# The softmax shift's row of the query tile, written by DMA instead of TensorE and ScalarE

### What is the reference?

```python
q = concat([(c_q @ W_UQ + b_UQ), (c_q @ W_QR + b_QR)])      # per head; c_q = h @ W_DQ + b_DQ
k = concat([(c_kv @ W_UK + b_UK), (h @ W_KR + b_KR)])       # c_kv = h @ W_DKV + b_DKV
attn = softmax(q @ k.T / sqrt(160))
x = layernorm(h + concat_heads(attn @ v) @ W_O + b_O)
x = layernorm(x + (silu(x @ wg.T) * (x @ wu.T)) @ wd.T)
```

### What was edited?

For heads 1 to 7 the two matmuls and the copy are gone. SyncE waits for the head's two shifts and issues two DMAs, each of which takes one column of 128 partitions (4 bytes each) and writes it as 128 consecutive elements of `q_hm`'s row 64. Head 0 keeps the matmuls and the copy. The identity is no longer halved, and the constant in `k_lo1` is -0.5 in place of -1.0, so the product is the same. The first scores of a head wait for the DMAs' semaphore in place of the copy's; the waits that had protected the PSUM tile `misc` through the copy now name the readers themselves.

```diff
+            def shift_row(hd):
+
+                sp.wait_ge(shift_ok, (hd + 1) * TT)
+                for t in range(TT):
+                    n = hd * TT + t
+                    sp.dma_start(q_hm[FEAT:FEAT + 1, n * P:(n + 1) * P].bitcast(F32),
+                                 shift[:, n:n + 1].bitcast(F32)).then_inc(row_dma[hd % 2], 16)
+
+            for hd in range(1, HEADS):
+                shift_row(hd)
...
-            nc.scalar.mul(ident_r[:, :], ident[:, :], 0.5).then_inc(ident_ok, 1)
+            nc.scalar.copy(ident_r[:, :], ident[:, :]).then_inc(ident_ok, 1)
...
-                if s == ROW_STEP and hd + 1 < HEADS:
-                    shift_row(hd + 1)
...
-            nc.vector.memset(k_lo1[FEAT:FEAT + 1, :].bitcast(F32), -1.0).then_inc(filled, 1)
+            nc.vector.memset(k_lo1[FEAT:FEAT + 1, :].bitcast(F32), -0.5).then_inc(filled, 1)
...
-                    pe.wait_ge(row_in, hd + 1)
+                    if hd:
+                        pe.wait_ge(row_dma[hd % 2], (hd + 1) // 2 * TT * 16)
+                    else:
+                        pe.wait_ge(row_in, 1)
...
-                if s == ROW_STEP and hd + 1 < HEADS:
-
-                    if hd < 2:
-                        pe.wait_ge(qlo_ok, hd + Q_EARLY)
-                    if hd > 1:
-                        pe.wait_ge(added, (hd - 1) * TT)
-                    rows(hd + 1)
...
-                    pe.wait_ge(row_in, hd + 2)
-
+                    pe.wait_ge(qlo_ok, hd + Q_EARLY)
+                    if hd > 1:
+                        pe.wait_ge(added, (hd - 1) * TT)
...
-                    pe.wait_ge(row_in, hd + 1)
+                    if hd > 2:
+                        pe.wait_ge(added, (hd - 2) * TT)
```

More of the change, by code:

```diff
@@ L187, in attention_ffn @@
         mx_ok, shift_ok, row_ok, row_in = (sem(n) for n in ("mx_ok", "shift_ok", "row_ok", "row_in"))
+        row_dma = [sem(f"row_dma{n}") for n in range(2)]
         score_ok, pf_ok, pv_ok = sem("score_ok"), sem("pf_ok"), sem("pv_ok")
```

### Where does the old version spend its time?

The page is one execution under the profiler, slowest core; times in us unless marked ns, Lnnn a source line. Parts: engine busy times, 40 slices in busy tenths (PEclk is TensorE's granted clock), DMA queues, the critical chain, the costliest instruction groups (busy, mean ns, idle before and its releaser), DMA issues.

```text
span 111.6 us, 2289 instructions; the slowest of 8 cores (110.3 to 111.6 us)
## 1 busy us (share of the span) xinstructions
PE 103.4 (93%) x847; PEld 71.5 (64%) x847; DVE 68.1 (61%) x159; ACT 56.3 (50%) x88; POOL 66.6 (60%) x77
## 2 busy tenths in 40 slices
PE   6989999999999999999999999999999999986920
PEld 2344457875957768594967768596676886542920
DVE  5203789479498484897698496767827014755442
ACT  3245493763456474365457456545735855921400
POOL 2028359549897766767679875967667697002020
PEclk9999999999999999999999999999999999999995
DMA  2899810010000000000000000000000000000001
GB/s 61 157 343 297 286 36 0 5 32 0 0 0 6 0 0 0 9 0 3 3 0 0 6 0 0 0 6 0 0 6 0 0 0 0 6 0 0 0 3 47
DMA packets 2095, 3.66 MB, mean 33 GB/s; under 512 B 257, under 2 KB 1123, under 8 KB 2084
## 3 DMA queue, kind: packets, MB, share of 16 engines
q1 hardware_dynamic: 1896, 3.21, 9.4%
q10 hardware_dynamic: 188, 0.30, 1.3%
HBM read 3.14 MB, written 0.13 MB: 29 GB/s over the span
## 4 chain that ended last, share of the span: by engine, by line
PE 79%; issue 7%; DMA 5%; DVE 4%; POOLq 1%; POOL 1%; SPq 0%; ACT 0%; DVEq 0%
PE score L708 16%; PE mscore L676 15%; PE ctx_ps L722 14%; PE score L709 14%; PE ctx_ps L717 7%; DMA xT_sb<-in_xT 5%; PE score L629 3%; PE misc L768 3%; DVE mx_part L446 2%; PE ctx_ps L650 2%; PE misc L636 2%; PE misc L683 1%; PE score L643 1%; POOLq L82 1%; POOL rstd L341 1%
## 5 line engine op out<-in xcount | busy, mean ns | idle before, releaser
L446 DVE TENSOR_REDUCE mx_part<-mscore 128x1 f32<-128x512 f32 x64 | 41.1, 684 | 18.5 <-PE mscore L676 18.1
L322 POOL TENSOR_TENSOR p_half<-p_f 128x512 f32<-128x512 f32 x30 | 39.7, 1324 | 15.0 <-ACT p_f L414 10.8
L414 ACT ACTIVATE p_f<-score 128x1024 f32<-128x1024 f32 x32 | 32.8, 1026 | 16.6 <-PE score L709 16.6
L708 PE MATMUL score<-q_hl,k_hi 128*128 128x256 f32 x128 | 34.0, 297 | 0.0
L709 PE MATMUL score<-q_hm,k_lo 65*128 65x256 f32 x128 | 32.2, 283 | 0.0
L708 PEld LDWEIGHTS score<-q_hl,k_hi 128*128 128x128 f32 x128 | 24.3, 190 | 3.7 <-issue 2.5
L709 PEld LDWEIGHTS score<-q_hm,k_lo 65*128 65x128 f32 x128 | 24.3, 190 | 0.4
L676 PE MATMUL mscore<-k_hi,q_hh 128*128 128x512 f32 x64 | 23.6, 427 | 0.5
L717 PE MATMUL ctx_ps<-p_f,vals 128*32 128x256 f32 x256 | 24.1, 384 | 0.0
L722 PE MATMUL ctx_ps<-p_half,ones 128*1 128x256 f32 x64 | 16.4, 378 | 0.0
L676 PEld LDWEIGHTS mscore<-k_hi,q_hh 128*128 128x128 f32 x64 | 10.9, 190 | 5.5 <-issue 4.4
(11 more groups left out here) (109 smaller groups left out, 106.8 us busy)
## 6 DMA issues: line engine op xcount, KB each, us to landing
xT_sb<-in_xT SPq DMA_DIRECT2D x4, 256.0 KB, 6.5
vw_sb<-in_vw SPq DMA_DIRECT2D x1, 900.0 KB, 9.1
wint<-in_ffw SPq DMA_DIRECT2D x1, 576.0 KB, 11.2
qw_sb<-in_qw ACTq DMA_DIRECT2D x1, 264.0 KB, 3.2
resid<-in_x SPq DMA_DIRECT2D x1, 128.0 KB, 9.7
out<-resid SPq DMA_DIRECT2D x2, 64.0 KB, 1.6
wq_parts<-wq_lo SPq DMA_DIRECT2D x1, 82.5 KB
latw_sb<-in_latw SPq DMA_DIRECT2D x1, 81.5 KB, 3.0
```

What stands on the lines that cost most here:

```text
L322: nc.gpsimd.tensor_tensor(p_half[g % 4][:, :], p_f[g % NP][:, 0:2 * T], p_f[g % NP][:, 2 * T:4 * T], ALU.add).then_inc(half_ok, 1)
L414: nc.scalar.activation(p_f[g % NP][:, :], score[g % 2][:, :], ACT.Exp, scale=SCALE).then_inc(pf_ok, 1)
L446: nc.vector.reduce_max(mx_part[:, hd * TT + t, c:c + 1], bank(4 + n % 2), AX.X).then_inc(piece_max, 1)
L708: nc.tensor.matmul(o, k_hi2[:, kt], q_hl[:, head_cols(hd)], start=True, stop=False)
```

### How fast was the old version?

| what | value |
|---|---|
| time, median of 3 | 113.36 us (113.16 to 113.39) |
| profiled execution | 113.41 us; span of the slowest core 111.6 us |
| spans of the 8 cores | 110.3 to 111.6 us, granted clock 0.987 to 0.999 |
| TensorE matmul busy | 103.4 us, 93% |
| VectorE / ScalarE / GpSimd busy | 61% / 50% / 60% |
| head period in the loop | about 9.75 us (shifts at 55.57 and at 65.32 us) |

### What was expected?

TensorE was taken to bound the kernel: 113.36 us less 0.84 us for seven matmul pairs, with no wait for the DMAs, gives about 112.5 us; forecast 112.6 us, as some gap may stay idle, range 112.0 to 114.8 us.

### Did it help?

Change in run time: +3.6%.

The changed kernel takes 117.25 us (median of 4, 117.10 to 117.84) against 113.30 us for the kernel before beside it: ratio 1.0359, 95% interval 1.0335 to 1.0384. The profiled execution took 117.1 us, with a span of 115.3 us on its slowest core, core 1; the cores now lie between 111.3 and 115.3 us, where they had lain between 110.3 and 111.6 us.

A forecast was written before the change was run, and what follows sets the result against it.

The forecast's parts named there:

- TensorE bounds the loop, ScalarE's copy brings nothing: Loop's chain of waits: nearly all matmuls, row matmuls 1% of span; the 0.36 us copies leaving ScalarE bring nothing more.
- Seven pairs of matmuls give 0.84 us: TensorE ahead of a head's scores: each removed row matmul pair takes 0.12 us, seven pairs 0.84 us.
- The row is complete 0.6 us before the scores: DMAs issued at about 56.1 and 56.5 us, row complete at about 58.1 us, 0.6 us early; nothing waits.
- One head stands for all seven: Lead from shifts to scores, 2.7 us, read from one head's stretch; saving and lateness counted seven times.
- Nothing else moves at that time: Unstated assumption while the row DMAs move: landing priced from the end stores, 1.6 us after issue, without other traffic.
- A late row costs its lateness: TensorE at each of seven heads' scores: a landing a little late costs 7 times its lateness.
- The way to the other side: Row DMAs' 4-byte elements land 3.2 us from issue; TensorE stalls 1.0 us in seven heads, about 119.5 us; slower: 0.31.

### Why was the prediction wrong?

The forecast was a faster kernel, 112.6 us with a range of 112.0 to 114.8; it took 117.25 us against 113.30. The main cause of the slower time is that the row lands later than TensorE needs it. A pair of DMAs needs about 2.6 us from its first issue when nothing else moves (0.5 us for the first issue, 2.1 us for the landing of the second), nearly all of the 2.7 us that lie between the shifts and the scores; a program load of 16 KB that meets the pair adds 0.6 to 1.3 us, and TensorE, which bounds the kernel, then stands still. In the packets of all 23 such pairs 9 or more of the 144 pieces of a row DMA start only as the load ends. With the same 14 DMAs issued a head earlier (old shifts in the row) the kernel took 113.40 us against 113.65 us for the kernel before; the waits, with what follows from them, are the whole loss.

- *TensorE bounds the loop, ScalarE's copy brings nothing*: right. Where no row was late, a head took 9.67 us in place of 9.75, though 0.36 us had left ScalarE.
- *Seven pairs of matmuls give 0.84 us*: mis-sized. A head whose row was in time gained 0.08 us, not 0.12; with every row in time the cores were 0.5 us shorter from the first shifts to the end, and the kernel gained 0.25 us in all.
- *The row is complete 0.6 us before the scores*: this step failed. It took a store's 1.6 us from issue to landing and 0.4 us for an issue; the row DMAs took 1.9 to 2.1 us undisturbed, and the second was issued 0.5 us behind the first. A margin of 0.1 us was left in place of 0.6. The Trainium skill (DMA: Bandwidth & Descriptors, section "Anatomy of one DMA — SWDGE (gpsimd) path") has about 2.0 us of fixed cost for a DMA on GpSimd's path; the 1.9 to 2.1 us here, from SyncE, agree in size.
- *One head stands for all seven*: failed too. In the kernel before, the scores of head 7 start at 86.66 us in core 0, 2.1 us after that head's shifts (84.55 us), as no pieces for a next head are left to compute; in the changed kernel that row is 0.4 us late even with normal landings.
- *Nothing else moves at that time*: not asked, and the largest part. The page of the kernel before already lists seven program loads of 16 KB, and its traffic line shows loads all through the loop. In the changed kernel they met the pairs of heads 2 and 6 in all cores, of head 3 in three and of head 7 in four. With 66 more instructions on TensorE ahead of the loop the loads came 4 to 6.5 us earlier (core 3 of both), heads 2 and 6 were on time in all cores, and the kernel took 114.13 us against 113.65 us: a loss of 0.5 us in place of 3.95, with the same loop. A load of 31 KB added beside a head whose row had been in time made it late in seven of eight cores.
- *A late row costs its lateness*: too little. Behind head 7's wait of 1.7 us the granted clock of core 1 fell to 0.50, the lower of TensorE's two levels (1.2 GHz), for over 3 us; beside a core of the same kernel that kept the higher one, this cost about 1.6 us more. With head 7's row made by matmuls again the kernel was slower than the one before by a ratio of 1.0106 (1.0034 to 1.0178) in place of 1.0359; in its traced execution neither head 7's wait nor the low clock behind it is left.
- *The way to the other side* named in the prediction, a landing 3.2 us after its issue because of the small elements, late by 1.0 us in each of seven heads, and 119.5 us, had the right direction and consequence, TensorE standing still for a late row, but not the reason: alone, such a DMA lands after 1.9 to 2.1 us. The lateness comes in three or four heads of a core, and its size goes by what else is on the way and by the shorter lead of head 7.

In core 1, the slowest of the changed kernel, the sum is: waits of 0.9, 0.6, 0.3 and 1.7 us, 1.6 us of low clock, less about 0.6 us for seven pairs (0.08 each): 4.5 us. Its span grew by 4.3 us (111.0 to 115.3), with first shifts 0.2 us earlier (16.44 for 16.64 us), which makes 4.5.

What stays open is why the low clock comes in cores 1 and 4 and not in core 2, after waits of 1.7, 1.5 and 1.5 us. In the run with 31 KB beside one head and 16 KB beside another the low clock followed a wait of 1.2 us ahead of head 7 in core 5 and not one of 1.4 us in core 0, so the length of the wait alone does not decide. It also stays open why the second issue of a pair is stretched in some of the meetings, and why the same load comes at different times in different cores.

### What carries over to other kernels?

Price a small DMA by its whole way from the ready data to the landing, issue by issue, and against the shortest lead of all repetitions, not of one. Where the margin is below the spread that other traffic gives (here 0.6 to 1.3 us), the bounding engine will wait in some repetitions; program loads count as such traffic, and here they moved when instructions were added ahead of the loop. Here a saving of 0.1 us of a busy engine per repetition was not worth a row that could come late by ten times as much.

### What did the runs show of the hardware that was not expected?

- Loads of TensorE's program, 16 KB at a time, delay small DMAs: beside them the second issue of a pair took 1.80 us in place of 0.59, or the landing of the second DMA 3.4 us in place of 2.1 (two heads of one core). Most of a row DMA's 144 packets passed the load, and 9, one sixteenth, started only as it ended. The Trainium skill (DMA: Bandwidth & Descriptors, section "Queues, rings and completion order") says that a DMA engine drains a whole packet of one queue, which it puts at some 9 to 17 descriptors, before it switches to another; the 9 that waited for the load's end fit that. A large piece is not needed: with 31 rows of 1 KB loaded beside a pair its landing came 0.8 us later as well, and the last 18 of its packets started behind the last of those rows.
- 66 more instructions on TensorE ahead of the loop moved the program loads by 4 to 6.5 us, and the kernel's loss was 0.5 us in place of 3.95.
- After a wait of 1.5 to 1.7 us TensorE was granted the lower clock for over 3 us in two cores of the changed kernel, and not in a third.
